# The clip of the quantised rows on GpSimd instead of VectorE, in a blur and adder-convolution kernel

**Trace summary.** One profiled execution on the slowest core, in us unless ns is written; L12 is line 12 of the kernel. 1 busy time (PEld: TensorE's weight loads), 2 busy tenths in 40 slices (PEclk: granted clock), 3 DMA queues, 4 the chain that ended last, 5 costly groups with the idle time before them and its releaser, 6 DMA issues.

```text
span 39254.5 us, 810707 instructions
## 1 busy us (share of the span) xinstructions
PE 27201.2 (69%) x345094; PEld 10936.3 (28%) x345094; DVE 33571.4 (86%) x17045; ACT 33624.0 (86%) x5266; POOL 7435.5 (19%) x6020
## 2 busy tenths in 40 slices
PE   5576776777677677766767776776777667666666
PEld 2222222222222222222222222222222222222222
DVE  1288888888888888888888888888888888899999
ACT  1288888888888888888888888888888888899999
POOL 1122222222222222222222222222222222200000
PEclk7788898888889888988988888888989889889999
DMA  1111111111111111111111111111111111110110
GB/s 57 57 36 41 36 38 39 38 36 38 41 34 40 36 39 38 36 41 36 37 39 39 35 39 41 34 38 37 40 36 38 41 36 36 38 32 22 24 24 18
DMA packets 542137, 1452.68 MB, mean 37 GB/s; under 512 B 54496, under 2 KB 186080, under 8 KB 464736
## 3 DMA queue, kind: packets, MB, share of 16 engines
q1 hardware_dynamic: 538464, 1395.50, 13.1%
HBM read 691.70 MB, written 672.14 MB: 35 GB/s over the span
## 4 chain that ended last, share of the span: by engine, by line
PE 37%; DVE 23%; POOL 17%; issue 16%; ACT 4%; DVEq 1%; POOLq 1%; DMA 1%; SPq 0%; ACTq 0%
PE sums L655 21%; DVE feat_d L571 20%; PE blurred L636 12%; POOL sp L359 10%; POOL sp L360 5%; ACT feat_a L432 4%; PE blurred L640 3%; DVE stats L501 2%; DVE res L542 1%; POOL sp L363 1%; PE sums L664 1%; POOL sp L361 1%; DVEq L570 1%; DMA xin<-x 0%; POOLq L220 0%
## 5 line engine op out<-in xcount | busy, mean ns | idle before, releaser
L571 DVE TENSOR_SCALAR feat_d<-xt,qw 128x8224 bf16 x13824 | 31560.4, 2353 | 4116.0 <-PE sums L655 4055.9
L432 ACT ACTIVATE feat_a<-xt,neg_qw 128x8224 bf16 x4608 | 32549.2, 7155 | 954.4 <-PE sums L655 927.0
L655 PE MATMUL sums<-feat_d,sel 128*32 128x512 bf16 x221184 | 14858.1, 400 | 6449.3 <-DVE feat_d L571 5005.7
L655 PEld LDWEIGHTS sums<-feat_d,sel 128*32 128x32 bf16 x221184 | 5475.6, 100 | 15574.0 <-DVE feat_d L571 8467.6
L655 PE MATMUL sums<-feat_a,sel 128*32 128x512 bf16 x73728 | 5253.0, 407 | 2797.3 <-ACT feat_a L432 2795.2
L636 PE MATMUL blurred<-xin,cst 128*128 128x512 f32 x8192 | 4302.6, 650 | 1612.1 <-POOL centre L361 1612.1
L363 POOL TENSOR_TENSOR sp<-stats,moment 128x1 f32<-128x1 f32 x256 | 468.6, 1831 | 21850.6 <-DVE moment L521 21850.6
L359 POOL TENSOR_TENSOR sp<-sp 128x1 f32<-128x1 f32 x2688 | 4070.2, 1514 | 484.8 <-POOL sp L359 251.2
L655 PEld LDWEIGHTS sums<-feat_a,sel 128*32 128x32 bf16 x73728 | 2050.8, 102 | 5264.8 <-ACT feat_a L432 3099.8
L636 PEld LDWEIGHTS blurred<-xin,cst 128*128 128x128 f32 x8192 | 1472.8, 199 | 3628.0 <-issue 3628.0
L664 PE MATMUL sums<-xt,sel 128*32 128x512 bf16 x36864 | 2474.3, 389 | 0.0
(11 more groups left out here) (44 smaller groups left out, 1840.6 us busy)
## 6 DMA issues: line engine op xcount, KB each, us to landing
xin<-x SPq DMA_DIRECT2D x129, 2048.0 KB, 9.1
x_scratch<-xin SPq DMA_DIRECT2D x128, 2048.0 KB, 7.5
res<-x_scratch SPq DMA_DIRECT2D x1024, 256.0 KB, 4.8
out<-res SPq DMA_DIRECT2D x1024, 256.0 KB, 4.0
xt<-q_scratch SPq DMA_DIRECT2D x256, 578.2 KB, 8.6
q_scratch<-q_int SPq DMA_DIRECT2D x256, 514.0 KB, 5.6
halo<-xin SPq DMA_DIRECT2D x2560, 12.0 KB
cst<-consts SPq DMA_DIRECT2D x1, 980.0 KB, 5.5
```

The lines of the kernel that those rows point to most:

```text
L432: nc.scalar.activation(feat_a[:, turn % A_SLOTS, :], xt[:, bass.ds(source + (tap // 3) * QP, FEAT)], ACT.Abs, bias=neg_qw[:, bass.ds(wcol ...
L571: nc.vector.tensor_scalar(feat_d[:, turn % D_SLOTS, :], xt[:, bass.ds(source + (tap // 3) * QP, FEAT)], qw[:, bass.ds(wcol + f * TAPS + ta ...
L655: ins = nc.tensor.matmul(sums[32 * j:32 * j + 32, r * W:(r + 1) * W], sel[:, f, :], feat[:, slot, at:at + W], start=(tap == 0 and f == 0), ...
```

**Old kernel.**

| | before |
|---|---|
| median of 3 runs (lowest, highest) | 39246.27 us (39232.73, 39248.5) |
| span of the profiled execution | 39254.5 us |
| VectorE (DVE) busy | 33571.4 us, 86% |
| ScalarE (ACT) busy | 33624.0 us, 86% |
| TensorE (PE) busy | 27201.2 us, 69% |
| GpSimd (POOL) busy | 7435.5 us, 19% |
| chain that ended last | PE 37%, DVE 23%, POOL 17%, issue 16%, ACT 4% |

**Task.**

```python
def _adder2d(qx, qw):
    # out[n,f,i,j] = -sum_{c,kh,kw} |patch - w|
    ...
qx = jnp.round(jnp.clip(x / 2**-7, -127, 127))      # forward value of _ste_quant
...
x = x + _L0_conv_ref(_gn(x))
x = x + _L1_conv_ref(_gn(x), L1_conv_weight)
```

**Change tried.** GpSimd does the clip directly after its second chain of coefficients, once the quantisation has signalled; VectorE's clip, and its place at step 71, are gone. The order of minimum and maximum is swapped. Who waits for the clipped rows is unchanged.

```diff
-        CLIP_STEP = 71
...
                 wait_counted(pool, sum_copied, 4 * g + 4)
                 chain(at, second, coefs_ready)
+                wait_counted(pool, q_int_ready, g + 1)
+                nc.gpsimd.tensor_scalar(q_out[:, :, 2:2 + W], q_int[:, :, 2:2 + W], QMAX, -QMAX, ALU.min, ALU.max).then_inc(q_ready, 1)
...
-            def clip_q(g):
-                dve.wait_ge(q_int_ready, g + 1)
-                nc.vector.tensor_scalar(q_out[:, :, 2:2 + W], q_int[:, :, 2:2 + W], -QMAX, QMAX, ALU.max, ALU.min).then_inc(q_ready, 1)
-
...
                 copy_sum(g, 3)
-                clip_q(g)
...
-                if step == CLIP_STEP:
-                    clip_q(g)
```

**Predicted.** VectorE and ScalarE were taken to feed TensorE in turn, with VectorE's clip on the path. 134 to 304 us saved, less 0 to 77 for GpSimd, likeliest 170, gave 39,080 us, between 38,900 and 39,280.

**After the run.** Run time stayed within half a per cent, up by 0.43%.

| | before | after |
|---|---|---|
| median (lowest, highest) | 39245.76 us (39232.73, 39248.5), 4 runs | 39410.41 us (39408.45, 39414.3), 4 runs |
| ratio, 95% interval | | 1.0043 (1.0028 to 1.0057) |
| span of the profiled execution | 39254.5 us | 39408.7 us |
| VectorE busy | 33571.4 us | 33433.7 us |
| GpSimd busy | 7435.5 us | 7901.2 us |

The kernel became 0.43% slower. The last two lines are worked out from the starts of the 128 quantisations in the two traces.

A forecast was written before the change was run, and what follows sets the result against it.

The forecast's parts named there:

- The clip lies on the path in all 110 steps, so each saves 1.22 us: VectorE's stretch before the sum freeing TensorE's accumulators: removing the clip saves 1.22 us per woven step, 134 us in all.
- The 1.54 us of issue goes away with the clip: Gap behind VectorE's clip, perhaps removed too: 1.54 us per woven step, raising the saving from 134 to 304 us.
- the comparison with the last stage: Steps without preparation cross the same loop boundaries with no gap inside their 54 features; ground for perhaps removing 1.54 us.
- a saving near 170 us: Whole kernel: likeliest saving 170 us, from 134 to 304 saved less 0 to 77, since part of the gap stays.
- GpSimd's price: GpSimd's added clip of 4096 elements per lane: 2.1 to 2.75 ns an element, estimated 8.8 to 11.5 us.
- The window before VectorE resumes: From quantisation's end to VectorE's resumption: 10.8 us with a shared port free; at worst 0.7 us shows, 77 us in all.
- the slower way that was named: GpSimd's clip at about 23 us holds VectorE's features: 1,010 us more, 40,260 us; slower overall had chance 0.11.

The follow-up runs named there:

- the kernel that took 39,086 us: The changed kernel with 22 one-element memsets added to VectorE's setup, its loop where the kernel before had it with 20; measured 39085.98 us in one run.

**Why the prediction was wrong.**

The forecast was 39,080 us, between 38,900 and 39,280, from 134 to 304 us saved; measured were 39,410 us, 165 us more than before. Two things failed: a cost that the sum did not have, and the saving itself. The 110 steps with preparation run in 55 chunks of two. VectorE's code jumps back once inside a chunk, at the end of its first step ("even"), and once to the next chunk, at the end of its second ("odd"). A reload is a jump back to code that must be fetched again.

**The main cause is the place of VectorE's code, a term that the sum did not have.** The change deletes instructions ahead of and in VectorE's long loop. The loop's start moved 2 instructions forward, across an edge of a block of code, and from then on the jump back inside each of the 55 chunks had to fetch its target again: 641 fetch packets instead of 366, and VectorE standing 2.3 us on average at a jump that had cost nothing. Adding two one-element memsets to the setup of the changed kernel, so that the loop lies where it did, took it from 39,410 to 39,222 us and back to 366 packets: the place cost 189 us. Conversely, the kernel before the change with 126 such memsets, its loop 2 short of the same place in the next block of 128, took 39,412 us with 642 packets, its clip still on VectorE. In the profiled executions the even steps went from a mean of 297.6 to 300.3 us, 55 x 2.7 = 150 us of the 154 us between them.

**"The clip lies on the path in all 110 steps, so each saves 1.22 us" failed.** With the loop put back where it was, the move alone saves 25 us (39,246 - 39,222), or 30 us against the kernel before timed beside it; the interval of that ratio, 0.9982 to 1.0002, does not exclude none. The traces of the two show where it went. In the odd steps the jump to the next chunk already waited for its code, and behind a reload most of the clip ran in time that would have been lost anyway: without it the four features start at 21.6 us after the quantisation instead of 22.3 us, and the step takes 300.24 us instead of 300.29. In the even steps the sum that frees TensorE's accumulators comes 1.1 us earlier, but the step is only 0.5 us shorter, 297.1 instead of 297.6 us. What takes up the rest there was not isolated. The changed kernel and the old one with reloads everywhere differ by 2 us: where every jump waits for code, the move saves nothing.

**"The 1.54 us of issue goes away with the clip" failed.** The row that the sum was built on was of a step that ended with a reload; the step next to it had no gap. The 1.54 us was the part of the reload that the clip did not cover; over the odd steps it averages 1.96 us. With the clip gone it did not go away but grew, to 2.4 us in the changed kernel. One boundary out of two kinds was read, and the comparison with the last stage, where code is fetched too (60 packets in 3,000 us) but VectorE's 54 features run without a gap, hid this. What covers the fetch there was not isolated.

**That a saving near 170 us exists at another place is luck.** With 8 memsets in the changed kernel and 6 in the old one, loops at the same place and no reload in either, the two take 39,039 and 39,211 us: 172 us for the move. But the forecast made it up from 1.22 us of clip and part of the 1.54 us gap, and neither kernel has a gap there. In the traces the old kernel's 68 shorter steps are 0.4 us longer than those of the changed one; the larger part comes from its other 41 steps, most near 299.7 us, with TensorE's granted clock at 0.88 instead of 0.90, which the forecast did not have.

**GpSimd's price was too high, harmlessly.** Forecast from f32 operations over 384 elements: 8.8 to 11.5 us. Measured: 3.60 us, 0.88 ns an element. The window before VectorE resumes did hold it, VectorE's features stayed at 2353 ns, and the slower way that was named (GpSimd holding VectorE up, 40,260 us) did not happen. The Trainium skill, "GPSIMD Engine Reference", section "Engine selection", calls one-input elementwise work on GpSimd roughly line-rate. The 3.60 us fit that better than the estimate did, though VectorE took 1.22 us for the same clip.

**What stays open.** That the buffer holds blocks of 128 instructions fits packets of 8.2 KB and the run with 126 memsets. How many blocks are held, and which is dropped when, is inferred, not settled. One reading fits every count: with edges every 128 instructions, the first just behind the 66th, the loop of 372 touches three blocks or four, and the places where it touches a fourth are those with packets, 5 for each step. The place 20 instructions behind the edge is one of them: its woven stage has as many packets as the changed kernel's, yet VectorE stood only 0.1 to 0.3 us at the jump, and the second packet came 1.0 and not 2.6 us after the first. That this spared the wait is inferred; why it came sooner is not shown. Nor was it settled why, with the clip on VectorE and no reload, over a third of the steps still take 299.7 us instead of 297; the traces show the lower granted clock in them, not which is the cause. The clock does not account for the steps with a reload: with the loop put back, the changed kernel's steps of 300.2 us have 0.901 and those of 297.1 us 0.898. The reload delays the sum by 2.5 us in the changed kernel (28.0 to 30.5 us) and lengthens the step by 3.2 us; where the last 0.7 us arise was not isolated.

**What to carry to other kernels.**

A change that adds or removes instructions on an engine with a long loop moves its jump targets, and this alone made 0.5% here: 189 us lost, and 183 us gained in the changed kernel when both jumps were freed of reloads. Compare the instruction-fetch packets of the two profiles first; if they differ, put the loop back where it was with a few idle instructions in the setup before judging the change. Read a boundary in several successive steps, not in one: steps that alternate (297 and 300 us) say that two boundaries differ, and taking away an operation in front of a wait for code saves little until the wait is gone. And an operation removed from the path saves its time only if the step gets shorter by as much: look at the step, not at the operation (here 1.1 us earlier, 0.5 us shorter).

**What the runs showed of the hardware.**

- A jump back to code that has been dropped left VectorE idle 2.3 us on average, after two queued features of 2.3 us each (changed kernel, even steps); the next feature started 1.8 to 1.9 us after the second fetch packet had ended. The profile names TensorE as the releaser, or issue; the packets of the instruction queue in a window around the jump give it away.
- Fetch packets at a jump need not stop the engine for long: the kernel that took 39,086 us has 550 packets between 2000 and 34800 us, the changed kernel 545, and its gap at the jump was 0.1 to 0.3 us on average, not 2.3 to 2.4.
- GpSimd clips 4096 elements per lane from int16 to bf16, minimum and maximum in one instruction, in 3.60 us; VectorE takes 1.22 us.
